# TensorE's down in front of the pairs of scores beside the maxima

**Profiler page.** The page is one execution under the profiler, slowest core; times in us unless marked ns, Lnnn a source line. Parts: engine busy times, 40 slices in busy tenths (PEclk is TensorE's granted clock), DMA queues, the critical chain, the costliest instruction groups (busy, mean ns, idle before and its releaser), DMA issues.

```text
span 601.0 us, 9893 instructions
## 1 busy us (share of the span) xinstructions
PE 542.8 (90%) x3594; PEld 333.6 (56%) x3594; DVE 482.6 (80%) x922; ACT 457.6 (76%) x724; POOL 225.0 (37%) x189
## 2 busy tenths in 40 slices
PE   4879989999899998999989998999989999999994
PEld 3545556565565645655566554656546555575442
DVE  4899886987869886898769978689786988689871
ACT  2867677896788778878778867779778878887772
POOL 5674423532244321554125432254223433154300
PEclk9999999998999999999999999999999999999996
DMA  6950006100251005400071000710025000530000
GB/s 169 304 218 17 4 16 232 53 2 2 59 207 35 3 2 165 136 0 3 2 245 54 1 3 3 244 54 2 2 44 221 19 2 2 161 122 1 4 1 19
DMA packets 27377, 42.56 MB, mean 71 GB/s; under 512 B 2504, under 2 KB 17920, under 8 KB 25152
## 3 DMA queue, kind: packets, MB, share of 16 engines
q1 hardware_dynamic: 27040, 41.77, 21.3%
q10 hardware_dynamic: 288, 0.16, 0.1%
HBM read 26.82 MB, written 2.25 MB: 48 GB/s over the span
## 4 chain that ended last, share of the span: by engine, by line
PE 47%; DVE 33%; issue 9%; ACT 9%; DMA 1%; SPq 1%; POOL 0%; DVEq 0%; ACTq 0%; POOLq 0%
PE y L428 10%; DVE probs L910 10%; PE gate_up L370 6%; PE gate_up L372 5%; PE gate_up L371 5%; DVE row_max L901 5%; DVE u_buf L891 4%; DVE s_buf L896 4%; PE values_misc L474 4%; DVE row_max L902 3%; PE values_misc L444 2%; PE scores L444 2%; ACT scores L632 2%; PE scores L463 2%; PE values_misc L485 2%
## 5 line engine op out<-in xcount | busy, mean ns | idle before, releaser
L1080 POOL TENSOR_TENSOR aw_buf<-s_buf,comb_all 128x512 f32<-128x512 f32 x128 | 168.0, 1313 | 246.5 <-DVE s_buf L896 168.1
L370 PE MATMUL gate_up<-xn_hi,gu_lo 128*128 128x512 f32 x256 | 130.7, 511 | 10.9 <-DVE probs L910 5.9
L428 PE MATMUL y<-aw_buf,dn_t 128*128 128x512 f32 x256 | 137.3, 628 | 0.0
L686 ACT ACTIVATE probs<-probs 128x768 f32<-128x768 f32 x128 | 106.7, 844 | 37.9 <-DVE probs L910 36.6
L896 DVE SCALAR_TENSOR_TENSOR s_buf<-s_buf,u_buf 128x512 f32<-128x512 f32 x128 | 112.1, 875 | 4.3
L662 ACT ACTIVATE s_buf<-gate_up,gate_bias 128x512 f32<-128x512 f32 x128 | 87.6, 684 | 22.6 <-PE gate_up L372 20.7
L372 PE MATMUL gate_up<-xn_hi,gu_hi 128*128 128x512 f32 x256 | 100.9, 394 | 0.0
L371 PE MATMUL gate_up<-xn_lo,gu_hi 128*128 128x512 f32 x256 | 100.4, 392 | 0.0
L668 ACT ACTIVATE u_buf<-gate_up,up_bias 128x512 f32<-128x512 f32 x128 | 87.6, 685 | 2.5 <-PE gate_up L372 2.5
L910 DVE TENSOR_TENSOR probs<-scores,bias 128x768 f32<-128x768 f32 x64 | 60.8, 950 | 33.0 <-PE scores L463 32.9
L891 DVE TENSOR_SCALAR u_buf<-u_buf 128x512 f32<-128x512 f32 x128 | 71.2, 557 | 10.7 <-ACT u_buf L668 10.7
(11 more groups left out here) (116 smaller groups left out, 700.8 us busy)
## 6 DMA issues: line engine op xcount, KB each, us to landing
comb_all<-comb_dram SPq DMA_DIRECT2D x16, 1024.0 KB, 6.9
q_rows<-qk_hi SPq DMA_DIRECT2D x16, 256.0 KB, 6.3
k_rows<-qk_hi SPq DMA_DIRECT2D x16, 256.0 KB, 6.3
x_in<-in_x SPq DMA_DIRECT2D x8, 256.0 KB, 3.3
probs<-in_gu_t SPq DMA_DIRECT2D x8, 256.0 KB, 4.8
bias<-dist_dram SPq DMA_DIRECT2D x4, 512.0 KB, 5.9
q_rows<-qk_lo SPq DMA_DIRECT2D x8, 256.0 KB, 6.4
k_rows<-qk_lo SPq DMA_DIRECT2D x8, 256.0 KB, 6.1
```

Source lines behind the costliest of these rows:

```text
L370: nc.tensor.matmul(dst, lo, rhs_hi, start=True, stop=False)
L428: nc.tensor.matmul(Y.ps[:], dn_t[:, k, :], aw_buf[:, k % AW_SLOTS, :], start=False, stop=False).then_inc(slot_free, 1)
L686: nc.scalar.activation(p, p, ACT.Exp).then_inc(probs_ready, 1)
L1080: nc.gpsimd.tensor_tensor(aw_buf[:, k % AW_SLOTS, :], s_buf[:, k % SU_SLOTS, :], comb_all[:, k // 2, :], ALU.mult).then_inc(weighted, 1)
```

**Old kernel.**

| | before |
|---|---|
| median of 3 runs | 601.15 us |
| time of the profiled execution | 602.85 us |
| its span | 601.0 us |
| granted TensorE clock, mean | 0.985 of full speed |
| busy share: PE, DVE, ACT, POOL | 90%, 80%, 76%, 37% |
| chain that ended last: PE, DVE, issue, ACT | 47%, 33%, 9%, 9% |
| the down (PE y L428) in that chain | 10% |

**Reference program.**

```python
xn = layernorm(x)
# attention: 16 heads of 8, causal, with a relative-position bias
q, k, v = xn @ Wq.T + bq, xn @ Wk.T + bk, xn @ Wv.T + bv      # split into heads
attn = softmax(q @ k.T + bias * SCALE + causal)
attention = (attn @ v) @ Wo.T + bo
# feed-forward: 8 experts of 256, top 4, every expert computed and weighted by combine
gate, up = split(xn @ gate_up_proj[e].T + gate_up_bias[e])
act = (clip(up, -7, 7) + 1) * min(gate, 7) * sigmoid(1.702 * min(gate, 7))
ffn = sum over e of combine[e] * (act @ down_proj[e].T + down_bias[e])
out = x + attention + ffn
```

**Change tried.** In every tile but the first, `down(k - LAG)` is called behind the two halves of gate and up and ahead of the chunk's pairs of scores. In the first tile it stays behind them.

```diff
                     for j in pairs[:1] if t == 0 else ():
                         max_scores(*j)
                     gate_up_half(k, 1)
+                    if k >= LAG and t > 0:
+                        down(k - LAG)
                     for j in pairs[1:] if t == 0 else pairs:
                         max_scores(*j)
                     if k == 12:
                         transpose_max(0)
                     if t == 0 and k == LAG:
                         pe.wait_ge(loaded["dn"], 16)
                         pe.wait_ge(loaded["late_w"], 16 * 2)
-                    if k >= LAG:
+                    if k >= LAG and t == 0:
                         down(k - LAG)
```

**Forecast.** The prediction took the maxima stage's chain over TensorE, with little slack, as the bound. Gain at chunk 10 and last down cancelled; waits for GATE added some 0.3 us a tile, 2.1 us in seven: 603.2 us, between 599.5 and 606.0.

**Effect.** Run time went up by 0.85%.

| | before | after |
|---|---|---|
| median of 15 runs each | 601.41 us | 609.56 us |
| lowest and highest | 599.38, 605.58 us | 604.14, 617.95 us |
| profiled execution: time, span | 602.85, 601.0 us | 604.14, 602.3 us |
| its mean granted clock | 0.985 | 0.989 |
| TensorE busy | 542.8 us | 542.6 us |

The kernel became slower: ratio 1.0085, with a 95% interval of 1.0054 to 1.0117. That ratio leaves out four executions of 614.9 us and more, which the median holds; without them the median is 606.02 us. The work is the same, and so is TensorE's busy time. Two things differ. Even the fastest execution is 4.8 us slower than the fastest one before. And the times spread: executions with a mean clock of 0.988 or 0.989 took 604.14 to 604.33 us, those with 0.983 or 0.984 took 605.82 to 606.1, those with 0.977 to 0.980 took 609.56 to 611.43, those with 0.964 to 0.969 took 614.9 to 617.95.

The account below looks back on a forecast made before the run.

Parts of the forecast that it names:

- the one won at chunk 10: Maxima stage, chunk 10: a down now fills TensorE's wait for seeds, a gain that pays for the down before the last scores.
- Direction: Whole kernel: chances of 0.49 for slower, 0.31 for within 0.2% and 0.2 for faster.
- the same work between the scores of neighbouring chunks: Maxima stage: one down (1.06 us) and one gate-and-up (about 1.4 us) in either order, so most of it keeps pace.
- The down and the bias product ahead of chunk 9: Before the scores of chunk 9: about 2.1 us added, expected hidden because VectorE takes up those maxima only at 330.95.
- zero so far: End of maxima stage: chunk 15's down before the last scores is paid for by the one gained at chunk 10.
- The wait for the gate's bank: Chunks 10 and 14: TensorE waits some 0.15 us for GATE; some 0.3 us a tile, 2.1 us in seven tiles.
- the down taken from behind the last scores gains nothing: Start of probabilities: no gain, as VectorE comes to the first ones straight from its own work at 353.61.

**Why the prediction was wrong.**

**The main cause.** The change moved one down in each of seven tiles from behind the last scores of the maxima to in front of them, and it costs time in two ways. On the path, the down in front of the last scores spends what the one won at chunk 10 had gained, and a gate that follows scores waits for its bank and starts more slowly: 0.62 us a tile at the last scores, 4.3 us in seven tiles. Behind the last scores TensorE then waits 0.77 us instead of 0.19 for the probabilities, and behind longer waits there its clock falls more often. The lengths of tiles show the first part as 0.6 us more a tile at full clock. The fastest executions, 604.14 us against 599.38, show 4.8 us in all; what the other 0.5 us are was not traced. The rest is clock: the median lies 5.4 us above the fastest execution after the change (609.56 - 604.14), and 2.0 us before it (601.41 - 599.38). 4.8 and 3.4 make the 8.15 us between the medians. The clock's part lies in the four executions of 614.9 us and more, with clocks of 0.964 to 0.969: the median of the other eleven, 606.02 us, is 4.6 above that before, no more than the first part.

**Direction: right.** Slower was given the highest chance, 0.49, and the same work between the scores of neighbouring chunks, in either order, did keep most of the stage at its pace. The down and the bias product ahead of chunk 9 were hidden, as forecast: VectorE took up those maxima 4.39 us behind its maxima of chunk 8 both times (330.95 - 326.56 and 330.55 - 326.16).

**The down in front of the last scores, "zero so far": right.** It was to be paid for by the down that fills a wait at chunk 10. With the last down alone put back behind the scores, the last scores came 0.85 us sooner than in the changed kernel and 0.23 sooner than before. So the other downs in front win something, and the last one spends it and more; what is left over is the small losses below.

**The wait for the gate's bank: right in kind, the term too small by half.** The bank GATE is free for TensorE's next gate only when ScalarE has read it. The forecast was 0.15 us at two places, 0.3 us a tile and 2.1 us in all. Measured is 0.62 us at the last scores of a tile, 4.3 us in seven. The wait itself was 0.17 us at chunk 11 and at chunk 15. The forecast left out that a gate that follows scores also starts more slowly: its first product took 0.50 to 0.53 us in the chain against 0.23 behind a down, while a down behind gate and up gave back 0.20 (0.86 against 1.06). Behind the transposes of the maxima in chunk 12 the first product took 0.35, 0.12 lost with nothing given back. So 0.27 us is lost before the scores of chunk 11, 0.12 in front of chunk 13 and 0.23 before chunk 15. With the gate of chunks 11 and 15 in another bank only 0.19 us of it came back, as the up then waited in its turn: its first weight load stood 0.30 us until ScalarE had read the up's own bank, and its first product took 0.35 us instead of 0.23. With 4.8 us in place of 2.1 the sum would have been 605.9 us, at the upper end of its range.

**The step that failed: "the down taken from behind the last scores gains nothing".** The forecast put this at nothing, as VectorE comes to the first probabilities from its own work. It does, and nothing is gained, but it costs. TensorE gets there one down sooner and has nothing to do: its wait at the second scores of the probabilities grew from 0.19 to 0.77 us. Behind such waits the granted clock falls to 1.2 GHz in some tiles; a fall of some 3.5 us before the change made its tile about 1.5 us longer (72.83 against 71.35). The prediction priced only the path and never asked what an idle TensorE does to its clock, although the profile before already had a mean clock of 0.985. Three runs show it. With only this wait made longer in the kernel before (1.04 us, by one down moved back), all clocks were at or below 0.966 and the median was 613.37 us, 10 us above before, while a tile without a fall took 71.35 us as before. With 0.46 us of useless products in that wait in the changed kernel, all clocks were 0.988 or more, and the times lay between 604.24 and 605.43 us. On the same chip, with the gate's bank exchanged and the wait left at 0.78 us, clocks of 0.967 and times up to 615.08 us stayed.

The Trainium skill, in "TensorE: Matmul & The Clock Gate", section "A second HAM failure mode: psum-queue depth-cycling", tells of a kernel in which short idle spells of TensorE between groups of matmuls made its clock go to and fro between the two rates. The traces here agree in so far as the clock halved behind waits of 0.77 and 0.42 us that follow each other; before the change it also halved behind 0.19 and 0.42 us, and in most tiles it did not halve behind either pair.

**The range.** 599.5 to 606.0 us would have held the fixed loss (604.84 us with the wait filled, on a chip where the kernel before took 603.19). It had no room for the clock.

**What stays open.** The wait before the change was 0.19 us and the clock did fall at times; with the filled wait it was 0.31 and none of ten executions had a mean clock under 0.988. In the last tile the wait is 1.20 and 1.21 us in the two traces of the changed kernel, and no fall followed it there. So it isn't the length of this one wait alone. The traces of the changed kernel have one fall in fourteen changed tiles, the one before two in seven: that its clock is lower in many executions rests on the mean clocks and on the runs with the wait made longer and filled, and the longest executions themselves were not traced. Useful or not, the added products also raise TensorE's work around it; which of the two counts was not taken apart.

**What to carry to other kernels.**

When an engine's work is moved ahead of a hand-over, ask where that engine will then stand idle, and price TensorE's idle time not only by the path but by the clock behind it. Look at the spread of the times and the mean clock of every execution before trusting one pair of traces: here the profiled execution after the change had the better clock of the two. Putting work in front of a wait pays only while the wait is there; the last item of such a row has no wait to fill and goes on the path in full (0.85 us here).

**What the runs showed of the hardware.**

A wait of about 1 us, once in each of six tiles of some 71 us, was enough to lower a kernel's mean granted clock to 0.960 to 0.966 and to cost 10 us of 603. The falls were not of one length: some 3.5 us before the change, about 7 to 10 us with the longest wait. And 0.46 us a tile of products that nobody reads made the changed kernel's median lower, 604.84 against 609.56 us, though these two medians were not measured side by side (the kernel before took 603.19 us beside the first and 601.41 beside the second).
